# Delta rule kernel: where TensorE computes the last value tap, and which copy ScalarE takes first

**Profiler page.** How to read it: one execution, slowest core, us unless ns; L and a number is a source line. 1 busy time by engine, 2 the same in 40 slices (tenths; PEclk the granted TensorE clock), 3 DMA queues, 4 the chain that set the end, 5 groups by cost and what they waited for, 6 DMA issues and landing times. The chain is left out here.

```text
span 4500.7 us, 155190 instructions
## 1 busy us (share of the span) xinstructions
PE 3822.9 (85%) x66245; PEld 2761.3 (61%) x66245; DVE 3116.3 (69%) x6104; ACT 1743.4 (39%) x3495; POOL 1599.9 (36%) x2519
## 2 busy tenths in 40 slices
PE   6999999856639999999999999999999996688860
PEld 5666666533326777777777777777777775555530
DVE  3777777747746777767777777777676653488858
ACT  1222222224423444444444444444443432377640
POOL 1333333311004545545555544445444453100001
PEclk6999999988859999999999999999999997799975
DMA  0222222236522222222222222222222221111105
GB/s 26 46 48 49 55 62 51 43 76 160 161 80 41 51 51 51 48 49 52 51 48 51 51 51 48 49 51 51 49 51 50 41 54 27 55 28 27 30 18 153
DMA packets 695239, 251.55 MB, mean 56 GB/s; under 512 B 529368, under 2 KB 660128, under 8 KB 694176
## 3 DMA queue, kind: packets, MB, share of 16 engines
q1 hardware_dynamic: 694560, 241.62, 24.4%
HBM read 154.63 MB, written 86.79 MB: 54 GB/s over the span
## 5 line engine op out<-in xcount | busy, mean ns | idle before, releaser
L1360 POOL TENSOR_TENSOR d_f<-d_ms,d_mhalf 128x16 f32<-128x16 f32 x64 | 238.6, 3729 | 980.5 <-DVE d_ms L1817 980.5
L1555 PE MATMUL d_pa<-d_wv,d_hs 128*128 128x512 f32 x1024 | 509.1, 631 | 4.4 <-issue 1.8
L1771 DVE SCALAR_TENSOR_TENSOR d_acc<-d_pa,d_cq,d_acc 128x512 f32<-128x512 f32 x576 | 431.5, 749 | 41.0 <-ACT d_acc L1393 25.3
L1370 POOL TENSOR_TENSOR d_prod<-d_ablk,d_tblk 128x15 f32<-128x15 f32 (+7 forms) x960 | 350.5, 365 | 161.1 <-DMA d_ablk<-a_blocks 89.3
L1374 POOL TENSOR_TENSOR d_tblk<-d_tblk,d_prod 128x28 f32<-128x28 f32 (+7 forms) x896 | 348.8, 389 | 70.2
L1530 PE MATMUL d_pa<-d_hq,d_wqk 128*128 128x259 f32 x768 | 228.8, 422 | 93.4 <-DVE d_acc L1771 56.4
L1555 PEld LDWEIGHTS d_pa<-d_wv,d_hs 128*128 128x128 f32 x1024 | 185.8, 196 | 178.2 <-issue 168.5
L1393 ACT ACTIVATE d_acc<-d_pa,d_cq 128x512 f32<-128x512 f32 x192 | 132.0, 688 | 420.3 <-PE d_pa L1530 418.8
L257 POOL TENSOR_TENSOR a_act<-a_act,a_cws 128x512 f32<-128x512 f32 x128 | 166.8, 1317 | 301.1 <-DMA a_cws<-cw_rows 168.2
L1596 PEld LDWEIGHTS d_pb<-d_of_head,d_sqT 128*128 128x128 f32 x2048 | 244.0, 195 | 41.3 <-issue 36.9
L1596 PE MATMUL d_pb<-d_of_head,d_sqT 128*128 128x2 f32 x2048 | 247.5, 251 | 0.5 <-ACT d_sqT L1398 0.5
(11 more groups left out here) (371 smaller groups left out, 9125.6 us busy)
## 6 DMA issues: line engine op xcount, KB each, us to landing
a_cws<-cw_rows SPq DMA_DIRECT2D x32, 1024.0 KB, 10.5
decays<-g_dec SPq DMA_DIRECT2D x16, 2048.0 KB, 7.4
d_dd<-decays SPq DMA_DIRECT2D x64, 512.0 KB, 4.2
d_hs<-h_t SPq DMA_DIRECT2D x512, 32.0 KB
t_blocks<-d_tblk SPq DMA_DIRECT2D x128, 128.0 KB, 1.7
a_blocks<-d_at SPq DMA_DIRECT2D x512, 16.0 KB, 1.7
d_ablk<-a_blocks SPq DMA_DIRECT2D x64, 128.0 KB, 2.1
d_tt<-t_blocks SPq DMA_DIRECT2D x512, 16.0 KB
```

The costliest lines, as they stand in the source:

```text
L1360: pool.tensor_tensor(f[:, :], ms[:, :], mhalf[:, :], ALU.pow).then_inc(sem("f_ready"), 1)
L1370: link(pool.tensor_tensor(prod[:, 0:n, 0:s + 1], ablk[:, s, s + 1:SB].unsqueeze(2).to_broadcast([P, n, s + 1]), tblk[:, 0, s, 0:s + 1].uns ...
L1555: last = pe.matmul(pa[:, B + m, :], hs[:, u % 2, t, :], wv[:, t, cols(m)], start=(t == 0), stop=(t == TAPS - 1))
L1771: last = dve.scalar_tensor_tensor(out=own, in0=raw(e)[:, :, t:t + QT], scalar=cq[:, t, col:col + 1], in1=own, op0=ALU.mult, op1=ALU.add)
```

**Starting point.**

| what | value |
|---|---|
| kernel, median of 3 | 4509.44 us |
| profiled execution, its own time | 4502.49 us |
| its span | 4500.7 us |
| TensorE matmul busy | 3822.9 us (85%) |
| VectorE busy | 3116.3 us (69%) |
| ScalarE busy | 1743.4 us (39%) |
| L1393 ScalarE, last filter tap into `acc`, mean | 688 ns |
| L1405 ScalarE, silu of a filtered block, mean | 625 ns |
| L1410 ScalarE, silu of half of the values, mean | 597 ns |
| L1771 VectorE, one of three filter taps on a block, mean | 749 ns |

**Task.**

```python
qkvz = x @ W_in
q, k, v, z = jnp.split(qkvz, 4, axis=-1)
b, a = jnp.split(x @ W_ba, 2, axis=-1)
qkv = jnp.concatenate([q, k, v], axis=-1).transpose(0, 2, 1)
qkv = conv(qkv, conv_w, causal, 4 taps, one filter per channel)
q, k, v = split(silu(qkv).transpose(0, 2, 1))
q = _l2norm(q) * HD ** (-0.5);  k = _l2norm(k)
def step(S, inp):
    qt, kt, vt, gt, bt = inp
    S = S * jnp.exp(gt)[..., None, None]
    pred = jnp.einsum('bhk,bhkv->bhv', kt, S)
    S = S + jnp.einsum('bhk,bhv->bhkv', kt, (vt - pred) * bt[..., None])
    o = jnp.einsum('bhk,bhkv->bhv', qt, S)
    return (S, o)
y = y * jax.lax.rsqrt(jnp.mean(y * y, axis=-1, keepdims=True) + 1e-06)
y = norm_w * y * jax.nn.silu(z);  out = y @ W_o
```

**Modification.** For the second half of the values, TensorE computes tap 3 after the fourth filter product `conv(p, u, 3)` and no longer ahead of the product of L1659. The semaphore `v_sum` rises with that tap. ScalarE, which walks its own order, takes the copy of `w5` ahead of the silu of this second half of the values, where it took it behind. No arithmetic is added or removed.

```diff
@@ ScalarE
                     square(u + 2, 0)
-                if then:
-                    act.wait_ge(sem("v_sum"), 2 * k + 2)
-                    silu(v[:, cols(1)], pa[:, B + 1, :]).then_inc(sem("v_taken"), 1)
                 if now:
                     act.wait_ge(sem("w5_sum"), i + 1)
                     for b in SEQS:
                         last = act.activation(w5[rows_of(b, 1), :, :],
                                               pb[rows_of(b, 1), 0, :].rearrange("p (h c) -> p h c", c=HB), ACT.Copy)
                     last.then_inc(sem("w5_ready"), 1)
+                if then:
+                    act.wait_ge(sem("v_sum"), 2 * k + 2)
+                    silu(v[:, cols(1)], pa[:, B + 1, :]).then_inc(sem("v_taken"), 1)
                 if conv:
                     take_conv(p, u, 3)
                     silu_conv(p, u, 2)
@@ TensorE
                 if then:
-                    project_v(u + 1, 1, (1, 2, 3))
+                    project_v(u + 1, 1, (1, 2))
                 if now:
                     hold(sem("t4_ready"), i + 1)
                     for h in range(DH):
...
                     last.then_inc(sem("w5_sum"), 1)
                 if cv:
                     conv(p, u, 3)
+                if then:
+                    project_v(u + 1, 1, (3,))
                 if now:
                     hold(sem("w5_ready"), i + 1)
                     hold(sem("tt4_ready"), i + 1)
```

**Estimate beforehand.** The prediction took TensorE to bound the steps. The won wait was to be eaten by two new waits, leaving 63 x 0.4 us, about 25 us, on 4509: about 4533 us, range 4490 to 4560 us.

**After the run.** New time over old: 1.0098, so slower.

The changed kernel took 4552.91 us, the median of four runs (4543.96 to 4572.24), against 4515.4 us (4488.24 to 4530.4) for the kernel before: a ratio of 1.0098, with an interval of 1.0067 to 1.013. The profiled execution took 4543.96 us. It is slower, and by more than was forecast.

A forecast was written before the change was run, and what follows sets the result against it.

The forecast's parts named there:

- its one term: Sums of squares start late and the delay stays in each step: 63 x 0.4 us, about 25 us.
- the old wait goes: L1669's wait on TensorE for ScalarE's copy of w5, 33.9 us in 61 steps, was to vanish.
- the filter product gives back half of the moved tap: Fourth filter product, held by VectorE's third block, starts only 0.4 us earlier for a 0.9 us tap; L1669 starts as before.
- ScalarE's late copy of tt holds the sums of squares: Copy L1466 starts near 3036.75 instead of 3036.06, so the sums of squares, L1596, start 0.45 us late.
- What follows on TensorE runs back to back: After the sums of squares TensorE has no slack, so 0.4 us stays in each of 63 steps, about 25 us.
- strongest way to the other side: Fourth filter product meets no wait, tt's copy stays under the gate product: the whole 33.9 us is won, giving 4476 us.

**Why the prediction was right in direction and short in size.**

The prediction was 4533 us, 25 us over a kernel before of 4509 us, with a range of 4490 to 4560 us. The kernel took 4552.91 us, against 4515.4 us for the kernel before in the same comparison: 37.5 us more by the medians, 44 us by the ratio. The range held it and the direction was right. The sum was short: its one term, 25 us of direct delay, was really 19 us, and a second one, 15 to 25 us for TensorE's clock, was missing.

**Right: the old wait goes.** A step is the work on one chunk of tokens, and there are 64 of them. In a step's last level, TensorE waited for ScalarE's copy of the product w5 (L1669 in the kernel before), 33.9 us in 61 steps. With the change this is 3.5 us in 5.

**Right: the filter product gives back half of the moved tap.** The fourth filter product, `conv(p, u, 3)`, can't start before VectorE has taken the third filtered block, which the change doesn't move. It was to start about 0.4 us earlier and not 0.9, and did by 0.45 us (3032.53 against 3033.22, in steps that start 0.24 us apart). The wait is 17.1 us in 51 steps. The product after it, which reads the copy of w5, was to start where it stood and started 0.14 us earlier. With the tap ahead of the filter product and all else as in the changed kernel, the kernel took 4468.1 us. That is 23 us less than with the tap behind it and ScalarE's copy of tt put earlier.

**Right in kind, oversized: ScalarE's late copy of tt holds the sums of squares.** tt is the result of a step's last level, and TensorE waits for its copy before it makes the sums of squares of later keys (L1596). The silu of the values now waits for the late tap, and a filter tap and another silu follow before the copy. The copy was to start 0.69 us late and started 0.31 us late: the prediction added the full durations of the three operations, 1.92 us, and the copy started 1.59 us behind the first of them. The sums of squares were to start 0.45 us late and started 0.21 us late, and the products behind them 0.29 us. The prediction reckoned with 0.4 us a step. The median step grew by 0.30 us, 19 us over 63 steps.

**The step that failed: "What follows on TensorE runs back to back, so the delay stays in the step: 63 x 0.4 us is about 25 us."** The sum held no term for the clock. What follows did run back to back, but part of it at half clock. TensorE's clock has two levels, the lower at half the rate. In the changed kernel's trace, 18 stretches at the lower one, 61 us in all, begin within the first 1.5 us of the products behind the sums of squares, where the kernel before has none. In the step that was read closely those products take 3.34 us in place of 2.08 us.

Within the steps the time at the lower clock grew from 75 to 137 us. At 0.40 us of time for each, an estimate from the same trace (78 runs of the kernels tried, each against the mean of its kernel, give 0.38), this is 62 x 0.40 = 25 us. With the 19 us of direct delay this gives 44 us, and the measured difference is 37.5 us by the medians and 44 us by the ratio of 1.0098. In the one pair of traces of the two kernels the 63 steps grew by 34 us in all, which leaves 15 us for the clock: its share is known to some 10 us. So the forecast of 25 us came as near as it did in part by luck, as its one term was too large and another was missing.

**The main cause, stated outright.** The change makes ScalarE complete tt about 0.3 us too late for TensorE's sums of squares. This one wait costs its own idle time, 19 us, and, about as much again, TensorE's clock. Four runs show it:

- With ScalarE's copy of tt put ahead of one silu, and everything else of the change kept, the kernel took 4491.5 us, 61 us less than the changed kernel and 21 us less than the kernel before.
- With one extra copy added on ScalarE in the kernel before, which makes tt late in the same way and has nothing of the change, the kernel took 4568.0 us, 62 us more than its runs of the kernel before, with 18 such stretches of lower clock.
- With a repeated product of 256 columns on TensorE in the gap of the changed kernel, which leaves its median step as long, the kernel took 4525.3 us, 27.6 us less than the changed kernel. The same filler took 24 us off the kernel before with the late copy, 4543.9 us against 4568.0. The sums of squares start no earlier with the filler; what the records show to differ in either pair is the clock: a run has 711 against 804 us at the lower level, and 734 against 811 us.

With ScalarE's new order alone, and TensorE's order as before, the kernel took 4518.7 us, 6 us more than the kernel before: the swap of the two ScalarE operations isn't the cause by itself.

The prediction's strongest way to the other side, 4476 us with no wait of the filter product and the copy of tt hidden, was the right mechanism for another order: with the tap ahead of the filter product both hold, and the kernel took 4468.1 us.

What stays open: the kernel with the copy of tt first gained 21 us, of which the direct part and the clock explain 14. The interval of its ratio, 0.9927 to 0.9975, is 11 to 33 us, so the rest may be noise. Nor do the runs tell whether the filler keeps the clock up because it closes the idle time or because it adds work.

**What to carry to other kernels.**

Work that is moved into a wait must end what the engine waited for: a tap of some 0.9 us was put behind an instruction that was itself held by VectorE, and the product that had waited started 0.14 us earlier in a step. One place earlier, ahead of that instruction, the tap let it start 0.52 us earlier, and the kernel took 45 us less than before. After such a move, follow the other consumer of the moved result through its engine's order up to the next semaphore that TensorE waits for. And where a change opens a new gap on TensorE, count its idle time once for the wait, and look at the granted clock behind it for a second bill, which here was of like size.

**What the runs showed of the hardware that was not expected.**

About 0.2 us of idle time on TensorE ahead of the sums of squares of a step (11.1 us in 56 steps) was enough to change its clock. Before the clock fell, TensorE had worked through the gate product, idled, and run the sums of squares, 16 weight loads with products of two columns each. It then ran at the lower of its two levels, 1.2 and not 2.4 GHz (a granted clock of 0.57 on average from 3039.60 to 3042.90 us, and 1.00 in the 4 us before). Not every step was hit: 18 of 63 were, in the changed kernel and in the kernel before with a gap alike. With 256 columns of repeated work in the gap none was, at the same step length, though the sums of squares started no earlier (the median is 9.86 us behind the step's joined-back products, and 9.78 us without the filler). So it isn't their late start as such that lowers the clock, but what TensorE does, or doesn't do, ahead of it. The Trainium skill, in TensorE: Matmul & The Clock Gate, Part 1, says that a hardware block sets the clock by how busy TensorE has been recently, with 1.2 and 2.4 GHz as the levels; its part "A second HAM failure mode: psum-queue depth-cycling" tells of another kernel, in which frequent short idle times between groups of matmuls make the clock swing. The filler runs agree with both: more work in the gap, less time at the lower level (811 to 734 us), and a shorter run (4568.0 to 4543.9 us).
